# Layer 0 of a four-layer graph network: the value product moved ahead of the attention, and the attention cut into four node-major passes

**Trace summary.** How to read it: one execution, slowest core, us unless ns; L and a number is a source line. 1 busy time by engine, 2 the same in 40 slices (tenths; PEclk the granted TensorE clock), 3 DMA queues, 4 the chain that set the end, 5 groups by cost and what they waited for, 6 DMA issues and landing times.

```text
span 568.2 us, 6864 instructions
## 1 busy us (share of the span) xinstructions
PE 484.2 (85%) x2387; PEld 272.4 (48%) x2387; DVE 376.5 (66%) x655; ACT 283.3 (50%) x334; POOL 118.0 (21%) x86
## 2 busy tenths in 40 slices
PE   0899299988965879979998789999579999899996
PEld 0545175433852323234334434336425777667774
DVE  4789946991874668588678977466854784452433
ACT  5542105210247999999936978827061332221221
POOL 5668907995110000000000000000110110000000
PEclk9999789999989889989999999999779999999999
DMA  8930000000001335333544178830000000000001
GB/s 302 408 109 0 0 0 1 0 1 1 0 2 56 141 147 214 147 131 160 233 148 147 39 272 272 314 132 1 1 0 1 0 2 0 1 1 28 29 1 42
DMA packets 15656, 49.46 MB, mean 87 GB/s; under 512 B 2370, under 2 KB 7436, under 8 KB 15628
## 3 DMA queue, kind: packets, MB, share of 16 engines
q1 hardware_dynamic: 15628, 49.09, 23.3%
HBM read 29.64 MB, written 19.44 MB: 86 GB/s over the span
## 4 chain that ended last, share of the span: by engine, by line
PE 49%; DVE 21%; issue 12%; ACT 6%; POOL 3%; DMA 1%; DVEq 0%; ACTq 0%; POOLq 0%; SPq 0%
PE ps L1738 8%; PE ps L1604 8%; PE ps L1724 6%; PE ps L1279 5%; PE ps L1487 5%; PE ps L1347 4%; PE ps L1648 3%; PE ps L1496 3%; DVE sb_ring L808 3%; ACT sb_tt L537 3%; DVE sb_tt L801 2%; POOL sb_shared L416 2%; DMA sb_shared<-spill 1%; DVE sb_stats L699 1%; PE ps L1434 1%
## 5 line engine op out<-in xcount | busy, mean ns | idle before, releaser
L537 ACT ACTIVATE sb_tt<-sb_frow,sb_f 128x1356 f32<-128x1356 f32 x44 | 62.0, 1411 | 0.7 <-DVE sb_f L905 0.7
L1738 PE MATMUL ps<-sb_shared,sb_ring 128*128 128x257 f32 (+1 forms) x242 | 59.7, 383 | 2.3 <-DVE sb_ring L1170 2.3
L1347 PE MATMUL ps<-sb_ring,sb_vs 128*128 (+1 forms) x132 | 51.5, 546 | 4.5 <-POOL sb_vs L410 4.5
L1604 PE MATMUL ps<-sb_shared,sb_h 128*64 128x512 f32 x132 | 51.5, 544 | 3.0 <-DMA sb_shared<-spill 2.9
L405 POOL TENSOR_TENSOR sb_bnv<-sb_bnv,sb_mhalf 128x1 f32<-128x1 f32 x6 | 3.3, 544 | 237.7 <-DVE sb_bnv L979 237.7
L1170 DVE SCALAR_TENSOR_TENSOR sb_ring<-sb_adj_t,sb_epsv,sb_ring 128x384 f32<-128x384 f16 (+1 forms) x44 | 24.7, 569 | 41.7 <-ACT sb_ring L652 41.7
L652 ACT ACTIVATE sb_ring<-ps 128x384 f32<-128x384 f32 (+1 forms) x44 | 19.9, 452 | 64.9 <-PE ps L1724 64.9
L1604 PE MATMUL ps<-sb_ring,sb_h 128*64 128x512 f32 x132 | 51.5, 545 | 0.0
L1487 PE MATMUL ps<-sb_ring,sb_h 128*64 128x512 f32 (+1 forms) x144 | 45.5, 588 | 6.8 <-DVE sb_ring L912 6.7
L1738 PEld LDWEIGHTS ps<-sb_shared,sb_ring 128*128 128x128 f32 (+1 forms) x242 | 43.0, 186 | 10.3 <-issue 3.0
L912 DVE TENSOR_TENSOR sb_ring<-sb_ring,sb_adj_t 128x1356 f32<-128x1356 f32 x24 | 37.2, 1569 | 12.6 <-ACT sb_ring L546 12.3
(11 more groups left out here) (195 smaller groups left out, 909.9 us busy)
## 6 DMA issues: line engine op xcount, KB each, us to landing
sb_shared<-spill SPq DMA_DIRECT2D x22, 678.0 KB, 5.1
spill<-sb_shared SPq DMA_DIRECT2D x15, 678.0 KB, 3.1
spill<-sb_ring SPq DMA_DIRECT2D x11, 678.0 KB, 3.2
sb_ring<-in_adj_t SPq DMA_DIRECT2D x4, 678.0 KB, 9.2
sb_ring<-spill SPq DMA_DIRECT2D x4, 678.0 KB, 6.1
sb_tt<-in_adj_t SPq DMA_DIRECT2D x3, 678.0 KB, 13.6
sb_wt<-in_mats SPq DMA_DIRECT2D x6, 256.0 KB, 10.1
sb_rinv<-in_adj_t SPq DMA_DIRECT2D x2, 678.0 KB, 16.6
```

Of the source, the lines that this page charges most:

```text
L537: act.activation(tt[:, (n % 3) * W:(n % 3 + 1) * W], frow[:, hd * W:(hd + 1) * W], ACT.Tanh, bias=f2[:, hd * T + j:hd * T + j + 1], scale= ...
L1347: last = pe.matmul(ps[:, f * NC + c, 0:n], vs[:, slot * D + f * P:slot * D + (f + 1) * P], ring[:, ds(((base + j) % RING) * W + a, n)], st ...
L1604: last = pe.matmul(ps[b * DH:(b + 1) * DH, pr * NC + c, 0:w], h[:, a:a + DH], tile_[:, slot * W + ca:slot * W + ca + w], start=start, stop ...
L1738: last = pe.matmul(ps[0:rows_, pass_banks(p) + k, 0:D + 1], ring[:, j * SW + k * P:j * SW + k * P + rows_], h3[:, j * H0:j * H0 + D + 1], ...
```

**Old kernel.**

| what | value |
|---|---|
| time before, median of 3 runs | 569.6 us (567.63 to 570.13) |
| the profiled execution: its own time | 570.02 us |
| the profiled execution: span of the profile | 568.2 us |
| PE, VectorE, ScalarE, GpSimd busy | 484.2, 376.5, 283.3, 118.0 us |
| mean granted TensorE clock | 0.961 |
| GpSimd busy in the first 142 us | 99.74 us |

**Task.**

```python
deg = jnp.maximum((adj != 0).astype(jnp.float32).sum(-1), 1.0)
h = jnp.maximum(_layernorm(x, axis=-1), 0.0)
# layer 0 (adj_a = adj_b = adj)
type_sum = adj @ h
attn_a = sigmoid(concatenate([type_sum, h], axis=1) @ Wa.T + ba)
attn_b = sigmoid(concatenate([type_sum, h], axis=1) @ Wb.T + bb)
v = h @ W_sa
scores = (v @ a_left)[:, None] + (v @ a_right)[None, :]
e = where(adj != 0, exp(-leaky_relu(scores, 0.01)), 0.0)
attn = e / (sum(e, axis=1, keepdims=True) + 1e-05)
x = x + sigmoid(attn_a * (attn @ v) + attn_b * (adj @ (h @ W_gcnb) + b_gcnb))
...
# layer 1 begins: the next layernorm, then per head f1, f2 and tanh/exp of every pair of nodes
h = jnp.maximum(_layernorm(x, axis=-1), 0.0)
...
# layers 2 and 3; deg is first used in layer 2
```

**Patch.**

- The value product `h @ W_sa` is made first, together with the source scores and the two gate columns, for all 11 source tiles (`h0`, 259 columns and a column of ones).
- `adj @ h` is made by three chunks of targets in place of all at once. Each chunk has two banks and is copied when it is done, and the `W_gcnb` products of a chunk stand among the aggregation of the next.
- The attention goes in four passes of three target tiles each (two in the last). Within a pass, source tile by source tile, TensorE multiplies the masked `e` (as the weights) by `h0` (257 columns). The result is node-major and its column 0 is the row sum. The tiles of `e` are 128 x 384, and 26 of them can be held.
- Each pass is mixed, passed through tanh, added to `x`, normalised, transposed and turned into layer 1's scores by itself, among the attention of later passes.
- GpSimd no longer sums `e` and `adj` nor copies `h`. The degrees are summed by VectorE among the encoder's masks, and the matmuls that finish them come at the end of the encoder's second product.
- The loops over tiles are unrolled. One weight load is ordered before the adjacency's.

```diff
+        HELD, LEAD = 26, 4
+        def e0_slot(n):
+            k = n % HELD
+            if k < 14:
+                return ring[:, k * SW:(k + 1) * SW]
+            buf, m = (rinv, gb)[(k - 14) // 6], (k - 14) % 6
+            return buf[:, m // 3 * NP + m % 3 * SW:m // 3 * NP + (m % 3 + 1) * SW]
+        def arg_slot(n):
+            return tt[:, n % 10 * SW:(n % 10 + 1) * SW]
...
-            def node_values(j, base):
-                pool.wait_ge(tile_used, base + j - 1)
-                pool.tensor_copy(vs[:, ds((j % 2) * D, D)], h[:, ds(j * D, D)]).then_inc(vs_ready, 1)
-            def sum_weights(j, base, before):
-                pool.wait_ge(tile_masked, base + j + 1)
-                pool.wait_ge(tile_summed, before + j)
-                pool.tensor_tensor(s_acc[:, 0:W], s_acc[:, 0:W], ring[:, ds(((base + j) % RING) * W, W)],
-                                   ALU.add).then_inc(tile_summed, 1)
...
-            def sum_adjacency(j):
-                pool.tensor_tensor(d_acc[:, 0:W], d_acc[:, 0:W], at[:, ds(j * W, W)],
-                                   ALU.add).then_inc(tile_summed, 1)
-                pool.wait_ge(tile_summed, j + 1)
...
+            def copy_aggregate(c):
+                act.wait_ge(agg_done, c + 1)
+                act.activation(part(ga, 0, c), ps[:, 2 * c, 0:CH[c][1]], ACT.Copy).then_inc(agg_act, 1)
+            def copy_values(t0, t1):
+                for t in range(t0, t1):
+                    act.wait_ge(h0_mm, t + 1)
+                    act.activation(h0v[:, t, 1:H0], ps[:, t % 4, 0:H0 - 1], ACT.Copy).then_inc(h0_copied, 1)
...
+            def score_exps(n0, n1):
+                for n in range(n0, n1):
+                    p, j = divmod(n, T)
+                    w = pass_cols(p)[1]
+                    act.wait_ge(tile_arg, n + 1)
+                    if n >= HELD:
+                        act.wait_ge(tile_used, n - HELD + 1)
+                    act.activation(e0_slot(n)[:, 0:w], arg_slot(n)[:, 0:w], ACT.Exp, bias=srt[:, j:j + 1],
+                                   scale=-1.0).then_inc(tile_exp, 1)
...
+            score_exps(0, 8)
+            copy_aggregate(0)
+            score_exps(8, 14)
+            copy_aggregate(1)
+            score_exps(14, 19)
+            copy_aggregate(2)
             act.wait_ge(xb_added, 2 * T)
             act.activation(gates, gates, ACT.Tanh, scale=0.5).then_inc(gate_tanh, 1)
-            with act.Fori(0, T) as t:
-                act.wait_ge(gate_attn, 1)
-                act.activation(xb[:, ds(t * D, D)], xb[:, ds(t * D, D)], ACT.Copy,
-                               scale=attn[:, ds(t + T, 1)]).then_inc(xb_scaled, 1)
-            with act.Fori(RING, T) as j:
-                act.wait_ge(tile_used, j - RING + 1)
-                act.wait_ge(tile_summed, T + j - RING + 1)
-                score_exp(j)
-            copy_aggregate(tile_used, B0 + T, gb)
-            for r in range(TR):
-                act.wait_ge(np_mixed, min(2 * r + 2, T))
-                e = e_pair[r % 2][:, 0:min(2, T - 2 * r) * D]
-                act.activation(e, e, ACT.Tanh, scale=0.5).then_inc(np_act, 1)
-            norm_apply(1)
+            act.wait_ge(gate_attn, 1)
+            for t in range(T):
+                act.activation(xb[:, t * D:(t + 1) * D], xb[:, t * D:(t + 1) * D], ACT.Copy,
+                               scale=attn[:, t + T:t + T + 1]).then_inc(xb_scaled, 1)
+            score_exps(19, 23)
+            mix_tanh(0)
+            score_exps(23, 26)
+            norm_apply(1, groups=(0,))
+            score_exps(26, 28)
+            copy_pass(0)
+            score_exps(28, 31)
+            copy_frow0(0)
...
-            def score_arg(j):
-                dve.scalar_tensor_tensor(tt[:, ds((j % 2) * W, W)], frow[:, 0:W], sr99[:, ds(j, 1)],
-                                         frow[:, W:2 * W], ALU.add, ALU.max).then_inc(tile_arg, 1)
-            def mask(n, j):
-                dve.wait_ge(tile_exp, n + 1)
-                w = ring[:, ds((n % RING) * W, W)]
-                dve.tensor_tensor(w, w, at[:, ds(j * W, W)], ALU.mult).then_inc(tile_masked, 1)
...
-            with dve.Fori(1, RING + 1) as j:
-                score_arg(j)
-                mask(j - 1, j - 1)
-            copy_aggregate(agg_done, 1, ga)
...
+            def score_arg(n):
+                p, j = divmod(n, T)
+                a, w = pass_cols(p)
+                dve.scalar_tensor_tensor(arg_slot(n)[:, 0:w], frow[:, a:a + w], sr99[:, j:j + 1],
+                                         frow[:, W + a:W + a + w], ALU.add, ALU.max).then_inc(tile_arg, 1)
+            def masks(n0, n1):
+                for n in range(n0, n1):
+                    if n + LEAD < N0:
+                        score_arg(n + LEAD)
+                    p, j = divmod(n, T)
+                    a, w = pass_cols(p)
+                    dve.wait_ge(tile_exp, n + 1)
+                    e = e0_slot(n)[:, 0:w]
+                    dve.tensor_tensor(e, e, at[:, j * W + a:j * W + a + w], ALU.mult).then_inc(tile_masked, 1)
...
+            def mix_pass(p):
+                a, b = PASSES[p]
+                dve.wait_ge(tile_used, B0 + (p + 1) * T)
+                dve.wait_ge(xb_scaled, b)
+                if b < T:
+                    note(dve.tensor_scalar(rs[:, a:b], ps[:, pass_banks(p):pass_banks(p) + b - a, 0], L0_EPS, None,
+                                           ALU.add))
+                else:
+                    for t in range(a, b):
+                        q = min(P, W - t * P)
+                        note(dve.tensor_scalar(rs[0:q, t:t + 1], ps[0:q, pass_banks(p) + t - a, 0:1], L0_EPS, None,
+                                               ALU.add))
+                dve.wait_ge(dve_own, own[0])
+                link(dve.reciprocal(rs[:, a:b], rs[:, a:b]))
+                link(dve.tensor_tensor(ca[:, a:b], attn[:, a:b], rs[:, a:b], ALU.mult))
+                for t in range(a, b):
+                    q = min(P, W - t * P)
+                    y = xb[0:q, t * D:(t + 1) * D]
+                    dve.scalar_tensor_tensor(y, ps[0:q, pass_banks(p) + t - a, 1:D + 1], ca[0:q, t:t + 1], y, ALU.mult,
+                                             ALU.add).then_inc(tile_mixed, 1)
+            def update_pass(p):
+                a, b = PASSES[p]
+                dve.wait_ge(pass_tanh, p + 1)
+                link(dve.scalar_tensor_tensor(x[:, a * D:b * D], h[:, a * D:b * D], 0.5, x[:, a * D:b * D], ALU.mult,
+                                              ALU.add))
+                for t in range(a, b):
+                    row_stats(t)
+                norm_half(1, p)
...
+            masks(16, 21)
+            mix_pass(0)
+            masks(21, 23)
+            update_pass(0)
+            masks(23, 29)
+            mix_pass(1)
+            masks(29, 31)
+            copy_f2(0)
+            update_pass(1)
+            masks(31, 39)
+            mix_pass(2)
+            masks(39, 40)
+            copy_f2(1)
+            masks(40, 41)
+            update_pass(2)
+            masks(41, N0)
+            mix_pass(3)
+            copy_f2(2)
+            update_pass(3)
+            copy_f2(3)
...
+            def add_degrees(j):
+                a = at[:, 0:W] if j == 1 else d_acc[:, 0:W]
+                if j > 1:
+                    dve.wait_ge(deg_added, j - 1)
+                dve.tensor_tensor(d_acc[:, 0:W], a, at[:, j * W:(j + 1) * W], ALU.add).then_inc(deg_added, 1)
...
+            enc_masks(0, 0, 2)
+            add_degrees(1)
+            enc_masks(0, 2, 3)
             copy_frow(2)
             enc_masks(0, 3, 4)
+            add_degrees(2)
             copy_frow(3)
-            enc_masks(0, 4, 6)
+            enc_masks(0, 4, 5)
+            add_degrees(3)
+            add_degrees(4)
...
-                        for part in (h_hi, h_lo):
-                            for c, (a, n) in enumerate(CH):
-                                last = pe.matmul(ps[:, f * NC + c, 0:n], at_tile(part, j * D + f * P, P),
-                                                 at_tile(at, j * W + a, n), start=start and part is h_hi,
-                                                 stop=stop and part is h_lo)
...
-            def weighted(base, vbase):
-                def tile(j, slot, start, stop):
-                    pe.wait_ge(vs_ready, vbase + j + 1)
-                    pe.wait_ge(tile_masked, base + j + 1)
-                    for f in range(F):
-                        for c, (a, n) in enumerate(CH):
-                            last = pe.matmul(ps[:, f * NC + c, 0:n], vs[:, slot * D + f * P:slot * D + (f + 1) * P],
-                                             ring[:, ds(((base + j) % RING) * W + a, n)], start=start, stop=stop)
-                    last.then_inc(tile_used, 1)
-                return tile
...
+            def node_values(t):
+                if t >= 4:
+                    pe.wait_ge(h0_copied, t - 3)
```

(156 more changed lines are left out.)

454 lines of the change are left out of this document (182 added, 272 removed).

**Predicted.** Layer 0 was taken as bound by VectorE, slow beside a busy GpSimd, and the encoder by ScalarE. 569.6 us less 32 up to the first tanh, plus 2 for degree sums, gave 540 us, range 527 to 554.

**Outcome.** Faster: a run takes 5.9% less time than it did.

| kernel | median | range | n |
|---|---|---|---|
| before | 568.62 us | 567.01 to 570.13 | 4 |
| after | 535.75 us | 535.05 to 537.69 | 4 |

The ratio is 0.9411, 95% interval 0.9382 to 0.9440: 32.9 us less. The profiled execution of after took 536.28 us, with a span of 534.4.

The account below looks back on a forecast made before the run.

Parts of the forecast that it names:

- layer 0 would get shorter ahead of an encoder that stays as it is: Layer 0, bound by VectorE, gets 32 us shorter; the encoder behind it stays ScalarE's, 19.47 us busy of 20.
- The first tanh of layer 1: End of layer 0: the first tanh comes at about 143 us in place of 175.5, 32 us won.
- the slow operations and a busy GpSimd side by side: Layer 0: VectorE's long operations are slow beside a busy GpSimd, an argument 4.11 us, a mask 3.34 on average.
- the graph products still end near 83 us: Layer 0, ahead of the attention: added value products and the removed wait for late copies leave the end near 83 us.
- the value products: Layer 0, ahead of the graph products' end: they add about 11 us of TensorE.
- TensorE needs 30 us for the attention matmuls and VectorE becomes the limit: Behind the graph products: 121 matmuls take TensorE 30 us, where weighted sums took 51.5; VectorE becomes the limit.
- VectorE's pair of argument and mask: Layer 0's attention: about 1.1 us a pair; some 28 of 44 pairs left after the graph products, 31 us.
- the last pass's tail costs 6 us: End of layer 0: the last pass's tanh, norm, transpose and scores add about 6 us.
- the degree sums cost 2 us: Encoder: ten degree sums mostly fit into VectorE's idle 5.9 us of 20; 2 us charged.

**Why the prediction was right.**

The forecast was 540 us, between 527 and 554, faster with a chance of 0.94. The kernel took 535.75 us, 32.9 less than 568.6, where 30 less had been forecast. That layer 0 would get shorter ahead of an encoder that stays as it is was right. The size of the gain came out well too, but with luck: most of the steps to it did not hold, and their errors cancelled. The first tanh of layer 1, which needs all of layer 0, was forecast at 143 us and came at 137: the graph products ended 13 us earlier than forecast, and the way from them took 7 us longer. Behind the first tanh 4.6 us were given back in place of 2.

**The main cause.** Layer 0 was held up by GpSimd's additions, and the change takes them away. With the additions of GpSimd and the waits for them left out of the old kernel (its row sums and degrees then stay zero) and nothing else changed, it took 548.1 us and not 569.7: 21.6 of the 33 us. The average mask over 1356 columns fell from 3.34 to 1.57 us. Of the 23 us that it won up to the first tanh, 14 lay ahead of the end of the graph products, where the old kernel's chain of waits holds no operation of GpSimd: there VectorE's slow operations cost the time, and not a wait for the sums. Behind them the two are not parted. With additions of the same kind put back into the new kernel, on data that nobody waits for in layer 0, it took 586.4 us, slower than the old one. Beside them an argument over 384 columns took as long as one whole GpSimd addition over 1356 (3.3 us), and 0.61 without them. With fills, which read nothing, in place of the additions it took 542.6 us, and the arguments kept their 0.61 us. The Trainium skill's page "SBUF — State Buffer" says in its section "SBUF: two separate sides" that a VectorE operation with two inputs in SBUF and a GpSimd operation that reads SBUF lock each other out for a whole instruction; these traces agree, with VectorE's operations 3.31 us apart beside additions of 3.23 us. The prediction had the slow operations and a busy GpSimd side by side, and named no price for it apart.

**The new form needs that relief, and it needs its overlap.** A blocked operation loses about as much whatever its width: over 384 columns an argument took up to 3.39 us in place of 0.61, over 1356 columns up to 4.40 in place of 1.63. So the same work cut into more operations can lose more. GpSimd's load cost the old form 23 us up to the first tanh (175.5 against 152.2) and a load of the same 22 additions the new one 53 (190.1 against 137.1). The two loads do not lie alike, so this is no clean price of the cutting: the new form's 53 us were all lost ahead of the attention, where TensorE waited 45.4 us in one piece for a copy behind slow operations in VectorE's list. Without the load, the new form is worth another 12.4 us (548.1 to 535.75). With the passes' updates, norms, transposes and scores put behind the attention, and without the matmuls that kept the clock there, the new kernel took 558.0 us, 22.3 more than with them in place, and more than the old form without GpSimd's sums. How much of these 22 us is the granted clock, which fell to 0.50, stays open: with filler matmuls in TensorE's waits it was back at 1.00, but the filler was too long and the kernel took 559.7 us.

**That the graph products still end near 83 us: wrong, 69.8.** The step took the value products (11 us forecast, 11.4 measured) as paid by the waits that go away. More went away. The first matmul of TensorE waited 9.1 us in place of 14.3, a group of products with 32 rows of output (3.6 us) went out, and so the aggregation began 4.0 us earlier in spite of the value products. TensorE's wait of 10.5 us, in one piece, for the copy of the aggregate, which stood in VectorE's list behind slow arguments and masks, went too. The old form without GpSimd's sums ends them at 68.7 us, and the new form with GpSimd's load at 122.8, so this part of the gain is the relief of VectorE as well.

**That TensorE needs 30 us for the attention matmuls and VectorE becomes the limit: wrong, TensorE needs 54 us and is the limit.** The term was read from the profile's count. In the profile of the kernel before, the like matmuls of layer 3 take 59.7 us beside a count of x242, and the forecast took half of that for 121 matmuls. But the profile records each of these f32 matmuls twice: the new attention's 121 matmuls are 242 records, and they took 54.2 us. That is no less than the weighted sums of the old form, which took 50.2 us once GpSimd's sums were out. So the new form wins nothing on TensorE's attention itself. VectorE's pair of argument and mask took 1.17 us, near the 1.1 forecast, but that did not set the pace: from the graph products (69.8 us) to the last attention matmul (126.8) VectorE was busy for 37.9 us of 57.1, where the forecast had given it 54 for the four passes, and TensorE was idle for 0.6.

**That the last pass's tail costs 6 us: somewhat too small, 7.1, and 10.2 with what belongs to it.** From 126.8 us the fourth pass goes through mix, tanh, update, statistics, norm, transposes and scores, one after the other, to the first tanh at 137.05. The tanh, norm, transposes and scores, which the forecast had priced at 6, are 7.1 us of it; mix, update and statistics are the other 3.1, which it had put among VectorE's work and which nothing hides here. The old form, without GpSimd's sums, had 32.0 us there. This is where its overlap pays. In all, the way from the graph products to the first tanh took 67.3 us where 60 were forecast; the 13 us at the products more than made up for it.

**That the degree sums cost 2 us: too small, and mostly in another place.** The lead over the old kernel fell from 38.4 us at the first tanh to 33.8 at the end. The encoder, where VectorE makes the ten sums, lost 1.0. Three more went at the embedding's transposes, which waited until VectorE had finished the degrees behind a decoder mask. With that finishing moved ahead, the wait fell from 4.7 to 2.5 us and the kernel took 533.9 us, 1.9 less.

**What to carry to other kernels.**

- Before work is cut finer, look at what runs on GpSimd beside it. A VectorE operation with two inputs in memory can pay a whole GpSimd operation each time, and here small ones paid as much as large ones. Here the same finer form was 33 us faster than the old kernel without that neighbour and 17 us slower with it.
- A wide operation that comes out longer than its columns explain (here a mask of 3.34 us in place of 1.57) can be a wait that the profile books as busy time. Compare it with the same operation in a stretch where the neighbour is idle.
- Check how many records the profile keeps for one matmul before a count prices it. Here an f32 matmul has two, an f16 one has one.
- When layers are cut into passes, much of the gain may lie in hiding each pass's serial steps under the next pass's matmuls; a wait placed for one small result (here the degrees) can give part of it back.

**What the runs showed of the hardware.**

- Beside GpSimd additions of 3.23 us over 128 x 1356, VectorE's two-input operations started 3.31 us apart and were recorded as up to 3.39 us long, where 0.55 to 0.61 is their own time. GpSimd's additions started 3.32 us apart (eleven from 54.9 to 88.1 us): operation by operation the two engines took turns.
- GpSimd fills, which read nothing, left two-input operations alone (611 and 550 ns) but held VectorE's casts and scalings with one input: a scaling of 128 x 128 took 2.36 us on average in place of 0.28, and one of 128 x 2816 took 3.77 in place of 1.62.
